# A Mamba block and attention on 8 cores: sums deferred, softplus split, bias rows spread, 14 C products on GpSimd

## The edit

It changes when work is issued and by whom:

- `POOL_C` has 14 steps in place of 11: 29, 33, 46, 54 and 80 come in, 40 and 81 go out. `DEFER` lists those whose `total` TensorE issues two steps later in place of one.
- Where the step before is in `POOL_C` and nothing else is placed there, TensorE makes the C row twice (the same values). `total` takes all 128 partitions as its contraction in the step before one of `POOL_C`, where it did so in the step itself.
- The tables of step numbers of softplus and of the gathers back are moved; the second part of ScalarE's softplus work gets a table of its own (`ROUND_AT`).
- Ahead of the first step: the four bias rows are spread between the token transposes; `aneg` is made first; the order of the scalings and the warming matmuls changes; GpSimd takes two of the half operations of the first tile's softplus.

```diff
@@ -58,25 +58,27 @@
 Z_AT = {**{n: n + 3 for n in range(3)}, **{57 + u: 2 * TILES + u for u in range(2 * TILES)}}
 DT_AT = {at + h: (i, h) for i, at in SPLUS.items() if i > 1 for h in range(2)}
 CENTER_AT, SPREAD_AT = {3 + h: h for h in range(2)}, {5 + h: h for h in range(2)}
-ROW_AT, COL_AT = 9, {10: 0, 11: 1}
-EXP_AT = {3: 1, 16: 2, 41: 3, 51: 4, 69: 5}
-LN_AT = {5: 1, 18: 2, 43: 3, 53: 4, 71: 5}
-REST_AT = {6: 1, 20: 2, 44: 3, 54: 4, 72: 5}
-RELU_AT = {7: 1, 21: 2, 45: 3, 55: 4, 73: 5}
-TIME_AT = {8: 1, 22: 2, 46: 3, 56: 4, 74: 5}
-DTX_AT = {11: 1, 24: 2, 47: 3, 57: 4, 75: 5}
+ROW_AT, COL_AT = 10, {10: 0, 11: 1}
+EXP_AT = {3: 1, 18: 2, 40: 3, 50: 4, 69: 5}
+ROUND_AT = {4: 1, 19: 2, 41: 3, 51: 4, 70: 5}
+LN_AT = {6: 1, 22: 2, 44: 3, 54: 4, 73: 5}
+REST_AT = {7: 1, 21: 2, 44: 3, 54: 4, 73: 5}
+RELU_AT = {8: 1, 22: 2, 45: 3, 55: 4, 74: 5}
+TIME_AT = {9: 1, 24: 2, 46: 3, 57: 4, 76: 5}
+DTX_AT = {12: 1, 26: 2, 47: 3, 59: 4, 78: 5}
 CONV_AT = {at + k: (n, taps) for n, at in enumerate([11, 14, 17, 20, 23, 26]) for k, taps in enumerate([(0, 1), (2,), (3,)])}
 BC_AT = {31 + TILES * h + j: (h, j) for h in range(2) for j in range(TILES)}
-FEAT_AT, BACK_AT = 62, {g: kt for kt, g in enumerate([65, 66, 69, 70, 71, 77, 78, 79])}
+FEAT_AT, BACK_AT = 62, {g: kt for kt, g in enumerate([69, 70, 73, 75, 79, 81, 83, 84])}
 PRE_AT = {82 + 4 * h + k: (h, k) for h in range(2) for k in range(4)}
 OUT_AT = {49 + 2 * n + q: (n, q) for n in range(4) for q in range(2)}
-SILU_AT = {13: "z0", 30: "x1", 64: "z1"}
+SILU_AT = {15: "z0", 30: "x1", 64: "z1"}
 AHEAD = [at + n for at in SILU_AT for n in (1, 2)]
 HELD = [AHEAD[n] + B_RING - 1 for n in (0, 2, 4)]
 HALVES = [(g, h) for g in range(STEPS) if g not in AHEAD for h in range(2)]
 FIRST = {g: q for q, (g, h) in enumerate(HALVES) if h == 0}
 SPLITS = [g for g in FIRST if FIRST[g] % DA_RING == DA_RING - 1]
-POOL_C = [26, 37, 40, 58, 61, 81, 84, 87, 90, 93, 94]
+POOL_C = [26, 29, 33, 37, 46, 54, 58, 61, 80, 84, 87, 90, 93, 94]
+DEFER = [c for c in POOL_C if c % NS < NS - 1 and c + 1 not in POOL_C and c + 2 < STEPS]
 STORE_AT = 44
 SIDE = {*Z_AT, *DT_AT, *CENTER_AT, *SPREAD_AT, *CONV_AT, *BC_AT, *PRE_AT, *OUT_AT, *range(4, STEPS, NS)}
 
@@ -197,7 +199,7 @@
         spare = [dA[:, L:L + HALF], work[:, :]]
         turn_ps, xc_ps, gn_ps = [acc, crep], [dA[:, 0:L], dA[:, L:2 * L]], dA[:, 0:HALF]
         var_ps = [half(acc, 0), half(acc, 1), half(acc, 1), dA[:, HALF:L]]
-        lnb_ps = [b[0:CB, 0:2 * DI] for b in (dA[:, HALF:L], *spare, half(crep, 0))]
+        lnb_ps = [b[0:CB, 0:2 * DI] for b in (*spare, half(crep, 1), half(acc, 0))]
         plain = [dt[:, 1 + n, :] for n in range(TAPS - 1)]
         img_ps = dA[:, 0:L]
 
@@ -411,11 +413,11 @@
             keep_warm(1, idle)
             pe.wait_ge(stats, 5)
             pe.matmul(gn_ps[0:C, 0:1], gdev[:, 0, :], cvar[:, :], start=True, stop=True).then_inc(gvar_mm, 1)
-            keep_warm(1, idle)
+            keep_warm(3, idle)
             pe.wait_ge(w_in_ld, 16 * 3)
-            for br in range(BR):
+
+            def bias_row(br):
                 pe.matmul(lnb_ps[br], lnb[:, br, :], w_in[0:C, br, :], start=True, stop=True).then_inc(lnb_mm, 1)
-            keep_warm(2, idle)
 
             def turn_tokens(h):
 
@@ -454,30 +456,35 @@
                                    seq[:, i, PAD + HALF * h:PAD + HALF * (h + 1)], start=True, stop=True)
                 mm.then_inc(first_mm, 1)
 
+            bias_row(0)
             turn_tokens(0)
+            bias_row(1)
             pe.wait_ge(cdr_done, 1)
-            pe.wait_ge(wln_done, 1)
             center(0)
-            keep_warm(2, idle)
+            bias_row(2)
             for w in range(2):
                 spreads(0, w)
+            pe.wait_ge(wln_done, 3)
+            turn_tokens(1)
+            pe.wait_ge(lrs_done, 1)
+            bias_row(3)
+            center(1)
+            pe.wait_ge(pad_set, 2)
             pe.wait_ge(wln_done, BR)
-            turn_tokens(1)
-            center(1)
-            keep_warm(2, idle)
-            pe.wait_ge(lrs_done, 1)
-            spreads(1, 0)
-            pe.wait_ge(pad_set, 2)
             pe.wait_ge(tn_done, 1)
             project(0, 0)
+            spreads(1, 0)
             spreads(1, 1)
             for j in range(1, TILES):
                 project(j, 0)
-            keep_warm(2, idle)
             pe.wait_ge(tn_done, 2)
+            keep_warm(1, spare[0])
+            pe.wait_ge(lrs_done, 3)
             for j in range(TILES):
                 project(j, 1)
-            keep_warm(2, spare[0])
+            keep_warm(3, spare[0])
+            pe.wait_ge(taps_done, 3 * (TAPS - 1))
+            keep_warm(4, spare[0])
 
             pe.wait_ge(w_ld, 16 * 4)
             for j, h in ((0, 0), (0, 1), (1, 0), (2, 0), (1, 1), (2, 1)):
@@ -531,9 +538,11 @@
                     return
                 if g:
                     pe.wait_ge(hC_done, dve_products(g))
-                for i in range(2):
-                    for h in range(2):
-                        mm = one_hot(s, slice(LO * h, LO * h + LO), i, h, t, half(crep, h))
+                twice = g - 1 in POOL_C and g not in SIDE
+                for _ in range(2 if twice else 1):
+                    for i in range(2):
+                        for h in range(2):
+                            mm = one_hot(s, slice(LO * h, LO * h + LO), i, h, t, half(crep, h))
                 mm.then_inc(crep_mm, 1)
 
             def total(g):
@@ -551,7 +560,7 @@
                 for b in range(2):
                     for h in range(2):
                         own = slice(LO * b, LO * b + LO)
-                        rows = slice(0, P) if g in POOL_C and g + 1 not in SIDE else own
+                        rows = slice(0, P) if g + 1 in POOL_C and g + 1 not in SIDE else own
                         mm = pe.matmul(half(acc, b)[LO * h:LO * h + LO], ident[rows, own], half(hst[rows, g % H_RING, :], h),
                                        start=s == 0, stop=s == NS - 1)
                 mm.then_inc(sum_mm, 1)
@@ -697,10 +706,12 @@
                 replicate(g)
                 if g == 0:
                     project_z(2)
+                if g - 2 in DEFER:
+                    total(g - 2)
                 if g and g - 1 not in POOL_C:
                     total(g - 1)
                 beside(g)
-                if g - 1 in POOL_C:
+                if g - 1 in POOL_C and g - 1 not in DEFER:
                     total(g - 1)
             pe.wait_ge(scan_done, STEPS)
             pe.wait_ge(pre_done, 2)
@@ -761,27 +772,27 @@
                     dst = xh[:, 2, :] if n == TAPS - 1 else plain[n]
                     nc.scalar.mul(half(dst, h), half(start[2], h), prm[:, 0, 2, PRM_W + n:PRM_W + n + 1]).then_inc(plain_done, 1)
 
+            act.wait_ge(prm_in, 16)
+            nc.scalar.activation(aneg[:, :, :, :], prm[:, :, :, PRM_A:PRM_A + NS], ACT.Exp).then_inc(a_step, 1)
+            act.wait_ge(a_step, 1)
+            nc.scalar.mul(aneg[:, :, :, :], aneg[:, :, :, :], -1.0).then_inc(a_step, 1)
             square(0)
             act.wait_ge(var_mm, 2)
             nc.scalar.activation(rs[0], acc[0:C, :], ACT.Ln, bias=eps[0:C, :]).then_inc(lrs_done, 1)
             root(0)
             square(1)
-            act.wait_ge(prm_in, 16)
+            newest(0, 0)
             act.wait_ge(var_mm, 3)
             nc.scalar.activation(half(rs[1], 0), var_ps[2][0:C], ACT.Ln, bias=eps[0:C, :]).then_inc(lrs_done, 1)
-            newest(0, 0)
             act.wait_ge(var_mm, 4)
             nc.scalar.activation(half(rs[1], 1), var_ps[3][0:C], ACT.Ln, bias=eps[0:C, :]).then_inc(lrs_done, 1)
             root(1)
             newest(1, 0)
             newest_pool(0)
-            nc.scalar.activation(aneg[:, :, :, :], prm[:, :, :, PRM_A:PRM_A + NS], ACT.Exp).then_inc(a_step, 1)
-            act.wait_ge(a_step, 1)
-            nc.scalar.mul(aneg[:, :, :, :], aneg[:, :, :, :], -1.0).then_inc(a_step, 1)
+            newest(0, 1)
+            newest(1, 1)
+            newest_pool(1)
             nc.scalar.preload_act_table_set("silu_and_others")
-            newest(0, 1)
-            newest_pool(1)
-            newest(1, 1)
 
             def silu_x(t, j, src):
                 nc.scalar.activation(xh[:, (TILES * t + j) % XH_RING, :], src, ACT.Silu,
@@ -873,8 +884,9 @@
                     act.wait_ge(dt_mm, 4)
                     act.wait_ge(ln_done, 1)
                     nc.scalar.activation(e_sp, acc[:, :], ACT.Abs).then_inc(abs_done, 2)
+                    copy_z(2)
+                if g == 1:
                     nc.scalar.activation(dt[:, 1, :], acc[:, :], ACT.Relu).then_inc(relu_done, 2)
-                    copy_z(2)
                 at = g - LAG
                 if at in Z_AT:
                     copy_z(Z_AT[at])
@@ -927,6 +939,8 @@
                     i = EXP_AT[g]
                     act.wait_ge(abs_done, 2 * i + 2)
                     nc.scalar.activation(e_sp, e_sp, ACT.Exp, scale=-1.0).then_inc(exp_done, 1)
```

(38 more changed lines are left out.)

## The program it belongs to

```python
tn = layernorm(tokens) * lw + lb
xh, z = split(tn @ in_proj.T)
xh = silu(causal_conv4(xh) + cb)
dbl = xh @ x_proj.T                       # 12 dt ranks, 16 B, 16 C
dt = softplus(dbl[..., :12] @ dt_proj.T + dtb)
A = -exp(A_log)
def step(s, inp):                         # over the 1024 tokens
    xt, dtt, bt, ct = inp
    s = s * exp(dtt[:, :, None] * A) + (dtt * xt)[:, :, None] * bt[:, None, :]
    return s, einsum('bds,bs->bd', s, ct)
y = (scan(step) + xh * D) * silu(z)
feat = y @ out_proj.T
x = x + gn(x) * sigmoid(sum of the four feats / 4)
```

## The kernel as it stood

| | before |
|---|---|
| time, median of 3 runs | 563.66 us (562.0 to 565.12) |
| profiled execution, its own time | 563.65 us |
| its span on the slowest core (core 3) | 561.9 us |
| spans of the 8 cores | 553.5 to 561.9 us |
| first scan starts | 59.37 us |
| last scan starts | 395.47 us |
| TensorE busy | 463.5 us (83%) |
| VectorE busy | 422.8 us (75%) |
| GpSimd busy | 346.8 us (62%) |
| ScalarE busy | 298.9 us (53%) |

### Profiler output for the unedited kernel

One profiled execution on the slowest core, in us unless ns is written; L12 is line 12 of the kernel. 1 busy time (PEld: TensorE's weight loads), 2 busy tenths in 40 slices (PEclk: granted clock), 3 DMA queues, 4 the chain that ended last, 5 costly groups with the idle time before them and its releaser, 6 DMA issues. The chain is left out here.

```text
span 561.9 us, 8730 instructions; the slowest of 8 cores (553.5 to 561.9 us)
## 1 busy us (share of the span) xinstructions
PE 463.5 (83%) x3288; PEld 214.2 (38%) x3288; DVE 422.8 (75%) x420; ACT 298.9 (53%) x565; POOL 346.8 (62%) x227
## 2 busy tenths in 40 slices
PE   5869697898987866799867655997769989998996
PEld 3423121221212211254112111243256787786784
DVE  3363989999999989999879999889544436552661
ACT  1396686854465574564576434335225517762383
POOL 5442889879985899989698999988210015000400
PEclk9998799999999998999978899699969999999998
DMA  6501964754973974855966559994060000000000
GB/s 150 162 1 46 238 148 129 190 133 114 227 185 106 236 186 125 200 143 148 203 164 161 128 140 218 240 238 109 0 232 5 0 2 2 2 1 1 2 1 16
DMA packets 22458, 66.51 MB, mean 118 GB/s; under 512 B 5120, under 2 KB 7232, under 8 KB 22160
## 3 DMA queue, kind: packets, MB, share of 16 engines
q1 hardware_dynamic: 21392, 64.30, 45.7%
q0 software_dynamic: 768, 1.57, 1.4%
q10 hardware_dynamic: 256, 0.08, 0.1%
HBM read 64.43 MB, written 1.51 MB: 117 GB/s over the span
## 5 line engine op out<-in xcount | busy, mean ns | idle before, releaser
L1048 POOL TENSOR_TENSOR m_dBx<-m_dtx,m_brep 128x1024 f32<-128x1024 f32 x95 | 222.0, 2359 | 34.3 <-DVE m_hst L1169 15.5
L814 ACT ACTIVATE m_dA<-m_dt,m_aneg 128x512 f32<-128x512 f32 x180 | 119.4, 686 | 128.0 <-DVE m_hst L1173 93.3
L1173 DVE TENSOR_TENSOR_SCAN m_hst<-m_dA,m_dBx 128x1024 f32<-128x1024 f32 x60 | 136.8, 2280 | 5.8 <-ACT m_dA L814 4.3
L501 PE MATMUL m_crep<-m_bcs,m_pickf 64*64 64x512 f32 x680 | 97.1, 642 | 52.2 <-DVE m_hst L1149 51.9
L555 PE MATMUL m_acc<-m_hst,ident 64*64 64x512 f32 (+1 forms) x768 | 111.3, 633 | 10.2 <-POOL m_hst L1035 4.5
L1149 DVE TENSOR_TENSOR m_hst<-m_hst,m_crep 128x1024 f32<-128x1024 f32 x85 | 101.8, 1197 | 8.2 <-PE m_crep L501 7.9
L1719 POOL COPY t_xw<-t_xnp 97x100 f32<-97x100 f32 (+2 forms) x66 | 15.9, 295 | 101.2 <-DVE t_xnp L1845 101.2
L501 PEld LDWEIGHTS m_crep<-m_bcs,m_pickf 64*64 64x64 f32 x680 | 19.2, 135 | 119.0 <-DVE m_hst L1149 97.3
L555 PEld LDWEIGHTS m_acc<-m_hst,ident 64*64 64x64 f32 (+1 forms) x768 | 29.4, 139 | 74.5 <-issue 51.0
L1180 DVE TENSOR_TENSOR_SCAN m_hst<-m_dA,m_hst,m_dBx 128x512 f32<-128x512 f32 x30 | 38.5, 1283 | 2.4 <-ACT m_dA L814 1.4
L1176 DVE TENSOR_TENSOR_SCAN m_hst<-m_dA,m_dBx 128x512 f32<-128x512 f32 x30 | 36.4, 1213 | 0.8 <-POOL m_dBx L1048 0.8
(11 more groups left out here) (263 smaller groups left out, 714.3 us busy)
## 6 DMA issues: line engine op xcount, KB each, us to landing
m_brep<-bc SPq DMA_DIRECT2D x190, 256.0 KB, 4.6
m_crow<-bc SPq DMA_DIRECT2D x22, 256.0 KB, 5.7
t_table<-in_table SPq DMA_DIRECT2D x1, 1526.0 KB, 8.4
t_table<-in_table SPq DMA_DIRECT2D x1, 1045.5 KB, 10.6
m_brep<-in_x SPq DMA_DIRECT2D x2, 384.0 KB, 3.6
feat<-m_fe SPq DMA_DIRECT2D x4, 192.0 KB, 3.7
m_hst<-in_w_in SPq DMA_DIRECT2D x1, 672.0 KB
m_cw<-in_convw SPq DMA_DIRECT2D x1, 672.0 KB, 7.1
```

The costliest lines, as they stand in the source:

```text
L501: return pe.matmul(dst[LO * i:LO * i + LO], pickf[rows, at, i:i + 1].broadcast_to([LO, LO]), half(bcs[rows, t, :], h), start=True, stop=True)
L814: nc.scalar.activation(dA_half(q), half(dt[:, i % DT_RING, :], h), ACT.Exp, scale=aneg[:, t, j, s:s + 1]).then_inc(dA_done, 1)
L1048: pool.tensor_tensor(dBx[:, g % B_RING, :], dtx[:, i % DTX_RING, :], brep[:, g % R_RING, :], ALU.mult).then_inc(dBx_done, 1)
L1173: dve.tensor_tensor_scan(out, dA[:, a:a + L], inp, 0.0, ALU.mult, ALU.add).then_inc(scan_done, 1)
```

## Expected

VectorE was taken to bound 59.4 to about 398 us, and a ScalarE, TensorE and VectorE chain the part before the first scan. Savings 3.5 + 1.0 + 3.6 + 3.0 - 2.0 = 9.1 us gave 554.5 us, range 549.5 to 560.

## Timing with the edit

Faster: a run takes 1.2% less time than it did.

| | before | changed |
|---|---|---|
| time, median | 564.28 us (562.0 to 565.12, 4 runs) | 557.12 us (556.65 to 557.54, 4 runs) |
| ratio, 95% interval | | 0.9879 (0.9847 to 0.9912) |
| profiled execution, its own time | 563.65 us | 556.65 us |
| its span on the slowest core (core 3 in both) | 561.9 us | 554.8 us |
| first scan starts, mean of the 8 cores | 59.25 us | 54.18 us |

A forecast was written before the change was run, and what follows sets the result against it.

The forecast's parts named there:

- the clock and the earlier taps: Ahead of the first scan: warming matmuls keep TensorE at full clock, earlier scalings start second-half taps sooner; 3.5 us saved.
- Softplus shared with GpSimd: Ahead of the first scan: two half operations, 0.64 us rows of VectorE, move to GpSimd; 1.0 us saved.
- Three products off VectorE: Loop: GpSimd takes fourteen products, not eleven, with time to spare; VectorE drops three of 1.20 us, 3.6 us saved.
- C rows by deferred sums and doubled matmuls: Loop: VectorE waits 7.9 us for TensorE's C rows; deferred sums and doubled rows take away about 3 us.
- GpSimd running late: Loop: the fuller GpSimd running late gives back about 2 us of the gain.
- The rival of the prediction: Fuller GpSimd makes VectorE wait for B products through most of the loop, clock falls at start: 567 us; slower 0.04.

## Afterwards

### Why the prediction was right in size and partly wrong in its terms

The prediction was 554.5 us with a range of 549.5 to 560 us; the kernel took 557.1 us, a gain of 7.2 us where 9.1 us were forecast. The main cause of the gain is the serial start. The first scan begins 5.1 us earlier in the mean of the cores (59.25 to 54.18 us), and the kernel before with the changes of the start alone had a ratio of 0.9882, the whole change 0.9879. For the start 4.5 us were forecast, for the loop of 96 steps 4.6 us; the loop gave 1.6 us.

- **The start, 3.5 us from the clock and the earlier taps, 1.0 us from softplus: the sum of 4.5 us was near the 5.1 us, the terms were not.** The clock was read rightly. With the new warming matmuls taken out TensorE idled 4.0 us, its granted clock fell to 0.50 (1.2 GHz), the twelve projections took 7.9 instead of 5.4 us, and the first scan came 2.1 us later. The prediction left out the bias rows altogether. Four of them stood in front of the first token transposes, where now one stands, and the transposes started at 16.3 and now start at 13.1 us; with the rows in front again, and two warming matmuls with them, the first scan came 2.0 us later. From the transposes to the first silu of a half tile the start alone changed takes 25.1 us as the kernel before does, so that no gain shows from the new order of ScalarE's scalings; that order wasn't tried by itself. The sum was near by luck: a part that was left out made up for parts that gave less.
- **Softplus shared with GpSimd, 1.0 us: it gave about 0.2 us.** From the end of the second copy of B, C and dt to the first scan it took 9.2 us before and 9.0 us after. VectorE lost two operations of 0.64 us, but two of those that stayed went from 0.64 to 1.34 and 1.25 us, each beside a GpSimd operation of 1.28 and 1.26 us; both engines read two operands from SBUF there. That this overlap is the reason is read from the trace, no run tried it.
- **Three products off VectorE, 3.6 us, with GpSimd said to have the time where they are put: this is the step that failed.** VectorE's products did shrink by 3.4 us, but with the old list of eleven products and all else changed the steps were 1.5 us shorter, not longer, than with fourteen. GpSimd didn't have the time at step 29. Its product there ran into VectorE's scan of step 31, whose two inputs both lie in SBUF: that scan took 7.1 us in place of 2.3 us. With this product alone put back on VectorE it took 3.7 us, the steps were 2.7 us shorter, and the kernel took 553.1 us, 4 us less than with the whole change.
- **C rows by deferred sums and doubled matmuls, 3.0 us: no gain showed in the sum.** VectorE waited 5.3 us for C rows before and 6.4 us after (means of the cores; the 7.9 us of the prediction were the slowest core's, and became 7.0). With eleven products the waits ahead of the last product fell from 5.4 us (start alone changed) to 3.3 us, so the deferral and the doubling may bring 2 us; but 2.2 us of new wait came at the last product, 0.9 us of it because TensorE makes the C row twice while VectorE waits, against 1.5 us less at the last gating. With fourteen products the prolonged scan also let the clock of TensorE fall to 0.50, and a C row soon behind it came 0.65 us late. The deferral and the doubling were not tried one at a time.
- **GpSimd running late, 2.0 us given back: a loss came, of another kind and larger.** Waits for dBx, the operand that GpSimd makes for each scan, stayed at 1.4 us (1.6 before). The loss came as longer scans, 17.0 to 21.4 us: 4.8 us more at step 31 and 2.0 us at step 65, 2.4 us less at two others.
- **Not foreseen: 4.8 us less waiting for ScalarE's decays.** They fell from 5.3 to 0.4 us. With the rounding part of softplus put back right behind its exp they rose to 2.9 us and the steps took 3.2 us more. This offset what the long scans cost.

That the time fell well inside the range is in part luck: the missed gain of the decays and the missed loss of the scans nearly cancelled. The rival of the prediction, a fuller GpSimd that makes VectorE wait for dBx through the loop and a clock that falls at the start as before, for 567 us, did not come: the waits for dBx stayed, and the granted clock was 1.00 through the projections.

The Trainium skill, page "SBUF — State Buffer", section "Who interferes with whom", says that a VectorE instruction with two SBUF inputs contends with a GpSimd instruction that reads SBUF, and that the loser blocks fully. The traces agree: the scans from SBUF took 2.3 us beside an idle GpSimd and up to 7.1 us beside a busy one, while the scans whose decays lie in PSUM kept their 2.28 us beside GpSimd all through. They show one thing more: GpSimd operations whose records begin after the scan's can still go ahead of it, as told at the end.

### What to carry to other kernels

Before work is moved from VectorE to GpSimd, look for the VectorE instructions near it that take both inputs from SBUF. A record that is longer than its siblings (7.1 beside 2.3 us here) can be a wait, though it counts as busy and is in no list of waits. Spare time of an engine over a long window says nothing of the place where it is spent; read the records at that step. In a serial start, list what stands in front of each engine's first critical instruction, and give TensorE something to do across a wait like the one of 4.0 us here, which let its clock fall just ahead of matmuls on the critical path (2.1 us of the first scan).

### What the runs showed of the hardware

The scan from SBUF at step 31 did not only wait for the GpSimd operation that was running when it was issued. It started in the trace at 159.46 us, and a GpSimd product (159.69 to 162.09 us) and a dBx (162.00 to 164.39 us) whose records begin later both went first; the scan ended at 166.54 us, and all eight cores show the same. With the product of step 29 back on VectorE, the scan of step 65 waited through the rest of three dBx on one core (274.98 to 281.73 us, GpSimd done at 279.58 us). So a row of queued GpSimd operations can cost more than the rest of one operation. Behind the scan of step 31 GpSimd's next dBx had to wait for VectorE's scans, 5.61 us, and every prolonged scan here ended 2.14 to 2.17 us behind the last GpSimd operation beside it, about its own 2.28 us: it got through when GpSimd paused.
